# Attention with routed experts: shorter step lags, smaller last units, eight fixed expert slots and idle matmuls

**Profile.** One profiled execution on the slowest core, in us unless ns is written; L12 is line 12 of the kernel. 1 busy time (PEld: TensorE's weight loads), 2 busy tenths in 40 slices (PEclk: granted clock), 3 DMA queues, 4 the chain that ended last, 5 costly groups with the idle time before them and its releaser, 6 DMA issues.

```text
span 302.0 us, 8950 instructions
## 1 busy us (share of the span) xinstructions
PE 238.1 (79%) x3112; PEld 197.0 (65%) x3112; DVE 222.0 (74%) x674; ACT 176.9 (59%) x342; POOL 139.0 (46%) x158
## 2 busy tenths in 40 slices
PE   0587997998998888798998867610399999999980
PEld 0325674775865665675767657510399999999970
DVE  7506976586987997984778973566189999999970
ACT  1436787476767757556664561100278888888840
POOL 2812171314525834736449351676025555555551
PEclk9999999799999999977999996555589999999996
DMA  7999999999999991000000000011121222222100
GB/s 194 318 230 261 250 216 281 178 275 297 284 268 265 271 270 45 22 1 29 11 2 29 11 27 12 19 38 54 38 64 52 80 67 80 63 73 66 46 22 0
DMA packets 49611, 36.31 MB, mean 120 GB/s; under 512 B 3087, under 2 KB 45460, under 8 KB 49568
## 3 DMA queue, kind: packets, MB, share of 16 engines
q1 hardware_dynamic: 46864, 31.11, 45.2%
q0 software_dynamic: 2272, 4.27, 4.3%
q10 hardware_dynamic: 432, 0.38, 0.5%
HBM read 14.11 MB, written 22.09 MB: 120 GB/s over the span
## 4 chain that ended last, share of the span: by engine, by line
PE 62%; DVE 18%; issue 8%; ACT 5%; POOL 2%; DMA 1%; POOLq 1%; SPq 1%; DVEq 0%; ACTq 0%
PE ps L839 12%; PE ps L850 11%; PE ps L747 9%; PE ps L758 7%; DVE Pr L569 6%; PE ps L734 5%; DVE mx L549 4%; PE ps L808 3%; PE ps L785 3%; PE ps L765 3%; PE ps L730 2%; PE ps L771 2%; ACT QT L442 2%; DVE lsub L596 2%; POOL rows_dram L341 2%
## 5 line engine op out<-in xcount | busy, mean ns | idle before, releaser
L415 ACT ACTIVATE PT<-ps 128x512 f32<-128x512 f32 x64 | 35.2, 594 | 51.3 <-PE ps L758 51.2
L388 POOL DMA_INDIRECT out<-ot,G x39 | 37.8, 969 | 47.6 <-DVE ot L711 47.3
L549 DVE TENSOR_REDUCE mx<-ps 128x16 f32<-128x1024 f32 x32 | 39.2, 1224 | 27.6 <-PE ps L734 27.3
L747 PEld LDWEIGHTS ps<-VB,PT 128*64 128x64 f32 x1024 | 34.1, 141 | 29.0 <-issue 29.0
L747 PE MATMUL ps<-VB,PT 128*64 128x18 f32 x1024 | 36.8, 214 | 16.3 <-ACT OT L408 8.2
L839 PE MATMUL ps<-xg,WR 128*128 128x128 f32 x312 | 42.9, 282 | 0.0
L365 POOL TENSOR_TENSOR Kb<-KT,hmask 128x512 f32<-128x512 f32 x32 | 33.2, 1041 | 19.2 <-PE ps L734 18.9
L850 PE MATMUL ps<-WR,hT 128*128 128x128 f32 x312 | 41.3, 276 | 0.0
L419 ACT ACTIVATE Pr<-Pr,rowany 128x1024 f32<-128x1024 f32 x32 | 36.7, 1147 | 7.2 <-DVE Pr L569 6.2
L839 PEld LDWEIGHTS ps<-xg,WR 128*128 128x128 f32 x312 | 39.6, 199 | 0.0
L341 POOL DMA_INDIRECT rows_dram<-row,posi x32 | 32.5, 1015 | 15.2 <-DVE row L582 7.7
(11 more groups left out here) (121 smaller groups left out, 379.5 us busy)
## 6 DMA issues: line engine op xcount, KB each, us to landing
rows_dram<-empty SPq DMA_DIRECT2D x32, 528.0 KB, 10.2
WA<-in_wpk SPq DMA_DIRECT2D x8, 578.0 KB, 9.7
G<-rows_dram SPq DMA_DIRECT2D x39, 66.0 KB
X<-in_x SPq DMA_DIRECT2D x8, 256.0 KB, 7.7
C<-in_ctxT SPq DMA_DIRECT2D x8, 256.0 KB, 7.2
XT<-in_xT SPq DMA_DIRECT2D x8, 256.0 KB, 6.5
out<-ot,G POOLq DMA_INDIRECT x39
rows_dram<-row,posi POOLq DMA_INDIRECT x32, 4.8
```

Source lines behind the costliest of these rows:

```text
L388: g.indirect_dma_start(out=out, out_offset=bass.IndirectOffsetOnAxis(ap=G[:, q, D + 1:D + 2].bitcast(I32), axis=0), in_=ot[:, q, :], in_of ...
L415: a.activation(PT[:, p % 2, 512 * m:512 * m + 512], ps[:, 4 + m, :], ACT.Copy).then_inc(freed[4 + m], 1)
L549: v.tensor_reduce(out=mx[:, i % 2, :], in_=psS.rearrange("p g (i k) -> p g i k", k=S), axis=AX.X, op=ALU.max).then_inc(s_mx, 1)
L747: last = mm(psPV[64 * b:64 * b + 64, 18 * j:18 * j + 18], PT[:, p % 2, 128 * j + 64 * b:128 * j + 64 * b + 64], VB[:, p // GP % 3, 2 * (p ...
```

**Starting point.**

| Stretch (us of the span) | TensorE busy | VectorE busy | GpSimd busy | granted TensorE clock |
|---|---|---|---|---|
| start, 0 to 20 | 8.64 | 9.59 | 9.67 | 1.00 |
| attention, 60 to 120 | 52.86 | 50.25 | 28.18 | 1.00 |
| drain, 190 to 210 | 5.63 | 12.35 | 14.92 | 0.50 |
| experts, 230 to 260 | 30.00 | 28.27 | 14.94 | 1.00 |

**Computes.**

```python
x = x + attention(layernorm(x), ctx, ctx, mask)      # 16 heads, DK = 8, Wq Wk Wv Wo and biases
xt = x.reshape(4096, 128); n = layernorm(xt)         # router is fed layernorm(x), too
p = softmax(n @ Wr + br); e = argmax(p); gate = max(p)
h = relu((n * ln_g + ln_b) @ W1[e] + b1[e])          # 128 -> 512
out = xt + gate * (h @ W2[e] + b2[e])                # 512 -> 128
```

**Modification.**

- Units: the last four pairs become a unit of three and a unit of one; lags get shorter (output projection 4 to 3, moments 6 to 4, powers 7 to 4, router 8 to 5, places 11 to 9, for the last three units 7). The loop ends four steps sooner. Small router tiles get two buffers.
- The order within a step: on VectorE the residual and place work move behind the softmax subtraction; on TensorE the output projection moves ahead of the projections of later groups; on GpSimd a unit's power stands ahead of the scatters of its step.
- The start: keys of group 0 are projected at step -4, those of group 1 at step 0; values of groups 0 and 1 at steps 0 and 1, through bank 6; the router's weight work moves from steps 0 to 2 to steps 2 to 4.
- The first eight slots are block 0 of each of the eight experts. They need no table, read rows at fixed places, and use the weights where they were loaded. The table covers the other 31 slots.
- Matmuls on a zero tile, with results that nobody reads: 14 at the start, 5 ahead of the first xn transposes, 16 ahead of the last unit's places, 30 ahead of the experts.

```diff
-NU = NG
+UNITS = [(GP * g, GP) for g in range(NG - 1)] + [(NP - 4, 3), (NP - 1, 1)]
+NU = len(UNITS)
-FIRST, LAST = -10, NP + 11
+FIRST, LAST = -10, NP + 7
+def group_ops(step):
+    early = {("k", 0): -4, ("k", 1): 0, ("v", 0): None, ("v", 1): None}
+    return [(name, g) for name, lead in (("k", 5), ("v", 4), ("xnT", 3), ("q", 2)) for g in range(NG)
+            if step == early.get((name, g), GP * g - lead)]
+def ranked_at(step):
+    return next((u for u, (first, n) in enumerate(UNITS) if first + n - 1 + (9 if u < NU - 3 else 7) == step), None)
+def part(u, m):
+    n = UNITS[u][1]
+    return range(0, min(n, 2) if n == GP else n) if m == 0 else range(2, n if n == GP else 2)
...
+        def weights(s):
+            return WA[:, s, :] if s < E else WR[:, s % NW, :]
...
             for s in range(SLOTS):
-                first = sp.value_load(slot[0:1, 1, s:s + 1], min_val=0, max_val=E * T)
+                if s < E:
+                    source = rows[T * s:T * s + P, :]
+                else:
+                    wait(sp, s_slot, 1 if s == E else 0)
+                    first = sp.value_load(slot[0:1, 1, s - E:s - E + 1], min_val=0, max_val=E * T)
+                    source = rows[bass.ds(first, P), :]
...
-                if (u := unit_at(i, 7)) is not None:
-                    pool.wait_ge(s_ve2, 2 * u + 2)
+                if (u := unit_at(i, 4)) is not None:
+                    first, n = UNITS[u]
+                    pool.wait_ge(s_ve2, 2 * u + 2)
...
-                    if (u := unit_at(i, 11 if k == 0 or i + 1 == LAST else 11 + k)) is not None:
...
+                for u, (first, n) in enumerate(UNITS):
+                    late = u >= NU - 3
+                    at = i - (first + n - 1 + (7 if late else 10))
...
+                    for k in range(n) if late and at == 0 else [at] if not late and 0 <= at < n else []:
                         scatter(u, k)
...
-                if (u := unit_at(i, 5)) is not None:
-                    residual(u, 0)
-                if (u := unit_at(i, 6)) is not None:
-                    residual(u, 1)
...
                                     op=ALU.subtract).then_inc(s_sub, 1)
...
+                if (u := unit_at(i, 3)) is not None:
+                    residual(u, 0)
+                if (u := unit_at(i, 4)) is not None:
+                    residual(u, 1)
...
+            def spin(n):
+                for _ in range(n):
+                    mm(ps[:, 0, :], idle[:, 0:P], idle[:], start=True, stop=True, skip_group_check=True)
...
+            pe.wait_ge(s_idle, 1)
+            spin(14)
...
+                if 0 <= i < 2:
+                    wait(pe, freed[6], nth("v", i) - 1)
+                    project_v(i, 6)
...
+                if (u := ranked_at(i)) is not None:
+                    n = UNITS[u][1]
+                    wait(pe, s_const, 17 if u == 0 else 0)
+                    spin(16 if u == NU - 1 else 0)
+                    pe.wait_ge(s_oh, u + 1)
...
+                    spin(5 if gr == 0 else 0)
                     pe.wait_ge(s_xn, GP * (gr + 1))
...
             mm(ps[0:1, 7, 0:E], ones[:, 0:1], oh[:, NU % 2, 0, :], start=True, stop=True).then_inc(s_tot, 1)
-            pe.wait_ge(s_slot, 1)
+            spin(30)
+            pe.wait_ge(s_we, 128)
```

More of the change, by code:

```diff
@@ L38, in wait, with unit_of @@
         eng.wait_ge(sem, value)
+def group_ops(step):
+    early = {("k", 0): -4, ("k", 1): 0, ("v", 0): None, ("v", 1): None}
+    return [(name, g) for name, lead in (("k", 5), ("v", 4), ("xnT", 3), ("q", 2)) for g in range(NG)
+            if step == early.get((name, g), GP * g - lead)]
 def unit_at(step, lag):
-    u, rest = divmod(step - lag - GP + 1, GP)
-    return u if rest == 0 and 0 <= u < NU else None
+    return next((u for u, (first, n) in enumerate(UNITS) if first + n - 1 + lag == step), None)
+def unit_of(p):
+    return next(u for u, (first, n) in enumerate(UNITS) if first <= p < first + n)
+def ranked_at(step):
[3 more added lines that the diff above has]
+    return range(0, min(n, 2) if n == GP else n) if m == 0 else range(2, n if n == GP else 2)
 def group_at(step, lead):
@@ L58, in fill_order @@
             bank[6].append(("pv", i - 2))
[L59 to L65, removed]
+        bank[7] += group_ops(i)
+        if 0 <= i < 2:
+            bank[6].append(("v", i))
+        if 2 <= i < 5:
+            bank[6].append(("weights", i - 2))
+        for name, u in (("o0", unit_at(i, 3)), ("o1", unit_at(i, 4)), ("r", ranked_at(i)), ("onT", unit_at(i, 2))):
+            if u is not None and (name != "o1" or len(part(u, 1))):
                 bank[6].append((name, u))
@@ L90, in build @@
         Wrc = sb("Wrc", [P, E])
+        idle = sb("idle", [P, 512], BF16)
         bqs = sb("bqs", [P, 1])
@@ L151, in build @@
         blk = sb("blk", [1, 4, E])
[L152 to L161, removed]
+        sl = sb("sl", [1, MORE, E])
+        le = sb("le", [1, MORE, E])
+        lc = sb("lc", [1, MORE, E])
+        se = sb("se", [1, MORE])
+        sc_ = sb("sc_", [1, MORE])
+        siota = sb("siota", [1, MORE])
+        sr = sb("sr", [1, MORE])
+        sr2 = sb("sr2", [1, MORE])
+        slotf = sb("slotf", [1, 2, MORE])
+        slot = sb("slot", [1, 2, MORE], I32)
         R, NW, LA, NA = 10, 3, 2, 2
@@ L401, in _, with copy_v @@
             a.activation(bqs[:], bq, ACT.Copy, scale=scale).then_inc(s_bqs, 1)
-            for i in range(FIRST, LAST):
[L404 to L408, removed]
+            def copy_v(gr, bank):
+                for h2 in range(2):
+                    src = ps[64 * h2:64 * h2 + 64, bank, :].rearrange("k (b j d) -> k b j d", b=2 * GP, d=DK)
+                    last = a.activation(VB[64 * h2:64 * h2 + 64, gr % 3, :, :, h2, 0:DK], src, ACT.Copy)
+                last.then_inc(freed[bank], 1)
+            for i in range(FIRST, LAST):
                 if 0 <= i - 1 < NP:
@@ L415, in _ @@
                         a.activation(PT[:, p % 2, 512 * m:512 * m + 512], ps[:, 4 + m, :], ACT.Copy).then_inc(freed[4 + m], 1)
+                if 0 <= i < 2:
+                    act.wait_ge(filled[6], nth("v", i))
+                    wait(act, s_cdve, 2 if i == 0 else 0)
+                    copy_v(i, 6)
+                if (u := unit_at(i, 2)) is not None:
+                    act.wait_ge(filled[6], nth("onT", u))
+                    if u >= 1:
+                        act.wait_ge(filled[6], last_o(u - 1))
+                    n = UNITS[u][1]
+                    a.activation(OT[:, 0:P * n], ps[:, 6, 0:P * n], ACT.Copy).then_inc(freed[6], 1)
                 if 0 <= i < NP:
@@ L419, in _ @@
                     a.activation(Pr[:, i % 2, :], Pr[:, i % 2, :], ACT.Exp, scale=rowany[:, 0:1]).then_inc(s_p, 1)
[L420 to L442, removed]
                 for k in range(GP):
@@ L449, in _ @@
                                      scale=rs1[:, gr % 2, k:k + 1]).then_inc(s_xn, 1)
-                if (u := unit_at(i, 9)) is not None:
+                for gr in (g for name, g in group_ops(i) if name == "k"):
+                    act.wait_ge(filled[7], nth("k", gr))
+                    wait(act, s_kb, GP * (gr - 1))
+                    a.activation(KT[:, gr % 2, :], ps[:, 7, :], ACT.Identity, bias=bk).then_inc(freed[7], 1)
+                for gr in (g for name, g in group_ops(i) if name == "v"):
+                    act.wait_ge(filled[7], nth("v", gr))
+                    if gr >= 3:
+                        act.wait_ge(filled[6], nth("pv", GP * (gr - 2) - 1))
+                    copy_v(gr, 7)
+                for gr in (g for name, g in group_ops(i) if name == "xnT"):
+                    act.wait_ge(filled[7], nth("xnT", gr))
+                    if gr >= 1:
+                        act.wait_ge(filled[7], nth("q", gr - 1))
+                    a.activation(xnT[:], ps[:, 7, :], ACT.Copy).then_inc(freed[7], 1)
+                for gr in (g for name, g in group_ops(i) if name == "q"):
+                    act.wait_ge(filled[7], nth("q", gr))
+                    wait(act, s_s, GP * (gr - 1))
+                    wait(act, s_bqs, 1 if gr == 0 else 0)
+                    a.activation(QT[:, gr % 2, :], ps[:, 7, :], ACT.Identity, bias=bqs[:, 0:1], scale=scale).then_inc(freed[7], 1)
+                if (u := unit_at(i, 6)) is not None:
                     act.wait_ge(s_lsub, u + 1)
                     wait(act, s_ls, u)
-                    a.activation(lex[:], lsub[:], ACT.Exp).then_inc(s_lex, 1)
-            act.wait_ge(s_slot, 1)
+                    n = UNITS[u][1]
+                    a.activation(lex[:, u % 2, 0:n, :], lsub[:, u % 2, 0:n, :], ACT.Exp).then_inc(s_lex, 1)
             act.wait_ge(s_we, 128)
             def stage_w1(s):
-                ex = act.value_load(slot[0:1, 0, s:s + 1], min_val=0, max_val=E - 1)
+                wait(act, s_slot, 1 if s == E else 0)
+                ex = act.value_load(slot[0:1, 0, s - E:s - E + 1], min_val=0, max_val=E - 1)
                 wait(act, b_up, s - NW + 1)
@@ L473, in _ @@
```

(125 more changed lines are left out.)

191 lines of the change are left out of this document (84 added, 107 removed).

**Outcome.** Faster: a run takes 3.1% less time than it did.

The changed kernel takes 0.9694 of the time before (95% interval 0.9625 to 0.9763): 302.59 us times 0.9694 is 293.3 us, 9.3 us less. Its profiled execution took 293.15 us, with a span of 291.4 us. Single runs of the changed kernel spread from 293.15 to 305.88 us (median 299.43) and those of the kernel before from 301.78 to 312.51 (median 303.26), with a mean granted TensorE clock of 0.94 in the fastest run of the changed kernel and 0.886 in its slowest; the ratio rests on the undisturbed ones.

What follows compares the result with a forecast made beforehand. Different limits were assumed: in-order projections at the slow matmul rate, waits between TensorE and VectorE in attention, GpSimd in the drain. Gains of 4 + 5 + 4 + 1 + 3 = 17 us off 302.6 gave 286 us, between 278 and 297.

Steps and rivals of the forecast that it cites:

- five terms: Whole kernel: gains of 4, 5, 4, 1 and 3 us, summed to 17 us off 302.6.
- attention: Attention steps: row maximum and attention matmul no longer wait for the residual; 0.6 us per four steps, 5 us in all.
- the last scatter: Drain after the last attention matmul: smaller last units save only waits; GpSimd's final scatter goes out about 4 us sooner.
- the first slots: Experts: busy TensorE cuts first up-projections from 1.71 to 0.89 us; 2 us with first down-projection, about 1 us of waits.
- the start: Before first scores: value and key matmuls leave, idle matmuls halve the rest; 5 us sooner, counted as 4.
- the way to a slower kernel: Drain and attention: queued power, delayed ranking and bank 6 order end near 308 us; slower by over 1% given 0.05.
- the second power queued behind five scatters: Drain on GpSimd, risk of slowing: the power waits for five scatters, 6.4 us.
- the held ranking: Drain, risk of slowing: idle matmuls hold the ranking for a few us more.
- the new order of bank 6: Steps, risk of slowing: costs half a us in each of 32 steps, 16 us.
- The first reads: Experts' beginning: the first eight block reads no longer wait for the table's register loads; 1 us.

**Why the prediction was right.**

The forecast was 286 us, between 278 and 297; measured were 9.3 us off 302.59, about 293.3 us. Direction and range held; of the 17 us forecast, 10.6 are in the profile. Three of the five terms were counted too high: attention (5 us forecast, 1.8 measured), the last scatter (4 and 1.1) and the first slots (3 and 1.7).

The main cause of the gain is the start: first scores 4.8 us sooner. It was put down to value and key matmuls that leave the path and to idle matmuls that speed up what stays, and counted at 4 us after what comes back; 3.9 us are left at the fourth step. With the old order of the projections and no idle matmuls the first row maximum came at 22.59 us again instead of 17.54. Either part alone is enough: old order with idle matmuls 18.72, new order without them 18.07. The idle matmuls bring the four pieces of work ahead of the first scores from 7.16 to 3.98 us in the old order. Once the order has taken values and second keys out, the query projection starts at 13.44 us with the idle matmuls and without, behind the second group's normalisation on GpSimd, VectorE and ScalarE, and they shorten only that projection, by 0.5 us.

Attention was to give 5 us, 0.6 in every four steps, since the row maximum and the attention matmul no longer wait for the residual; the profile shows 1.8. In mid-loop the term came out: the 17th to 20th step, at granted clock 1.00 in both, take 20.82 us instead of 21.36. Over the first 24 of the 31 steps the changed kernel gained 7.0 us, a part of it by luck, as three of them ran at a granted clock of 0.69 to 0.78 in the profile before. In the last seven it lost 5.2 (36.54 against 31.37 us). The step that failed is that the waits' end was counted as gain for every step, with nothing against it. The waits did go (idle time ahead of row maximum and reciprocal fell from 16.0 to 7.2 us between 60 and 160 us), but small operations on VectorE (router and first layernorm) stood still for 13.2 us there, against 5.1 before. They have two inputs in SBUF, and most of them end when GpSimd's multiplication of the key blocks ends. With that multiplication replaced by an iota, which reads nothing (the scores are left out by it), the one-hot compare fell from a mean of 1097 to 191 ns, the 21st to 24th step from 20.85 to 19.26 us, the last seven from 36.54 to 32.66, and the kernel's median from 299.43 to 289.27. The same edit left the kernel before where it was (0.9972, 0.9935 to 1.001). The Trainium skill, page "SBUF — State Buffer", section "Who interferes with whom", states that a VectorE instruction with two SBUF inputs contends with a GpSimd instruction that reads SBUF and not with one that only writes it; this case's traces agree for the multiplication and the iota (1097 and 191 ns). Beside GpSimd's power of 128x4, which reads SBUF as well, such operations kept their 0.16 us (at 94.90 and 115.52), so here a small read did not hold them. That a part of the gain was eaten there is shown. How much over the whole kernel is not settled: the 31 steps of the profiles put it at 3 us, but by them the kernel before gains 2.6, too; the times put it at 10. In between lie steps at a low granted clock and pauses of TensorE, which come at different steps in different runs, and the iota is shorter than the multiplication (0.58 against 1.05 us).

The last scatter was to go out 4 us sooner, with smaller last units; it went 1.1 us sooner, counted from the last row maximum. GpSimd was named as the limit of the drain, and is once it starts: two powers and eleven scatters almost without a gap. What was missed is that this queue starts late: the power of the three-pair unit waits 3.92 us with GpSimd idle, as its variance on VectorE comes after the last unit's residual. The idle matmuls ahead of the last ranking hold the last scatter for another 1.2 us (it waits 1.49 us, where most wait 0.30). Two of the three effects named in the forecast as the way to a slower kernel, the second power queued behind five scatters and the held ranking, did occur; together they cost too little to turn the result. The third, half a us in every step from the new order of bank 6, is not seen in the steps at granted clock 1.00, which got shorter. Nor does that sum come out: 6.4 us, a few more and 16 us on top of 302.6, less the 4 counted at the start, are over 320 us and not near 308.

The first reads were to come 1 us sooner without the table; from the last scatter to the first up-projection it is 1.2 us less. The reason was too small, though: in the changed kernel the table is done only at 206.2 us, and with all slots taken from it the first up-projection came 3.6 us later and the experts took 1.35 us more. With all slots from the table and the rest of the change in place, the stretch from the last row maximum to the first up-projection was longer than before the change (42.23 against 40.93 us): the fixed slots carry the gain at the end. Part of what they hide is of the change's own making, as the 16 idle matmuls hold the last ranking, and with it the table, from 196.4 to 200.3 us. What the shorter lags are worth without idle matmuls and without fixed slots was not run.

The faster clock at the first slots (granted 1.00 at the first up-projection, 0.50 before) was put at 3 us, and the experts' stretch is 1.7 us shorter. Without the late idle matmuls the experts take 2.3 us more, but start 1.7 us sooner counted from the ranking of the three-pair unit, and the kernel takes 0.9724 of the time before instead of 0.9694, with intervals that overlap, so that those matmuls by themselves are worth nothing that could be measured.

**What to carry to other kernels.**

Idle time that an order removes can come back as stretched instructions: after a reordering, compare the mean duration of each small VectorE operation as well as the waits, and look at what GpSimd reads beside the long ones. Two cures for the same stretch of the critical path don't add up; undo each alone and both together before either is credited. Fixing the first addresses ahead of a table pays when the table is late (3.6 us here), so look where the table stands in the new kernel, not in the old one.

**What the runs showed that was not expected.**

A blocked VectorE operation outlasts several GpSimd operations in a row: one of 0.19 us (one-hot compare) lasted 1.77 us, through a scatter and a key-block multiplication, and ended with the latter. The scatter does not hold it: at 80.76 us, beside a scatter with no multiplication right behind it, the same compare took 0.19 us. In the long case it stood still from 0.65 us before the record of the multiplication begins, so the record's start does not tell when the waiting starts.

Such a pause can be paid for twice. Where the one-hot compare held up the next step, TensorE had little to do and its granted clock fell; windows of the changed kernel (us, busy us by engine with counts, granted clock, DMA share, GB/s):

```profile
141.00:145.00 4.00, 3.33 (x63) 2.26 (x61) 3.90 (x6) 2.82 (x6) 3.64 (x4) 1.00 0.12 38
145.00:148.00 3.00, 1.32 (x8) 1.35 (x9) 2.63 (x4) 0.66 (x2) 0.00 (x0) 0.85 0.00 0
148.00:152.00 4.00, 4.00 (x51) 1.70 (x53) 1.83 (x7) 1.54 (x2) 0.00 (x0) 0.69 0.00 0
```

TensorE was busy for 1.32 of 3 us, and the mean granted clock of the next 4 us was 0.69, partly at the lower of its two levels. The step there took 6.53 us; in the kernel with slots from the table, where the same pause was not followed by a long step, 4.90. So the pause does not always bring the fall; in the other five profiled kernels with the changed order within a step and the multiplication that step ran at a mean granted clock of 0.56 to 0.80 and took 5.83 to 7.39 us.
